# Convolution, token norms and second attention of a hybrid network, rewritten as unrolled, overlapped streams

### Which function is being tuned?

```python
def _prune(x, thresh):
    amax = jnp.max(jnp.abs(x), axis=(2, 3), keepdims=True)
    return jnp.where(amax < thresh, jnp.zeros_like(x), x)
...
    h = lax.conv_general_dilated(x, dw_w, window_strides=(1, 1), padding=((1, 1), (1, 1)), feature_group_count=C_IN, dimension_numbers=dn)
    h = h + dw_b[None, :, None, None]
    h = jax.nn.relu(_bn(h, bn1_g, bn1_b, bn1_m, bn1_v))
    h = _prune(h, DW_THRESH)
    h = lax.conv_general_dilated(h, pw_w, window_strides=(1, 1), padding=((0, 0), (0, 0)), dimension_numbers=dn)
    h = h + pw_b[None, :, None, None]
    h = jax.nn.relu(_bn(h, bn2_g, bn2_b, bn2_m, bn2_v))
    h = _prune(h, PW_THRESH)
...
x = _L0_conv_ref(x, ...)
x = x + _L1_conv_ref(_gn(x), ...)
t = _to_tokens(x)
t = t + _L2_attn_ref(_ln_t(t), L2_attn_Wq, L2_attn_Wk, L2_attn_Wv)   # causal softmax(q k^T / sqrt(128)) v
t = t + _L2_ffn_ref(_ln_t(t), ...)
t = t + _L3_attn_ref(_ln_t(t), ...)
t = t + _L3_ffn_ref(_ln_t(t), ...)
```

### What was edited?

The convolution is unrolled over the batches with two buffers of everything. Four of the nine taps become matmuls with diagonal weights into PSUM; VectorE adds the other five. ScalarE writes the padded image, and VectorE finishes batch b - 1 between the taps and the pruning of batch b.

The token norm is unrolled. TensorE turns in the first three batches ahead and reads the residual itself; VectorE takes the statistics of two batches ahead; ScalarE normalizes half of the tiles. The copies by GpSimd are gone.

The attention becomes one stream of 64 tiles, in each batch in the order 0, 7, 1, 6, 2, 5, 3, 4. TensorE computes the scores of tile g + 2 between the transposes and the products of tile g, and the projections of the next batch are spread over four tiles. The transposed probabilities have two PSUM tensors of one bank each; ScalarE copies the first four blocks and VectorE the rest. The tiles share one output tensor. The masking matmul covers the diagonal block alone. The three functions give their semaphores back at their end, behind a barrier of all engines. The helper `pairs`, unchanged, moves to another place in the file.

```diff
 def layer1_conv(nc, t):
 
     SIDE, PAD = 32, 34
+    PE_TAPS = (0, 1, 2, 3)
+    DVE_TAPS = (4, 5, 6, 7, 8)
...
+        sem = Semaphores(nc, "c_")
+        ctx.callback(sem.give_back)
+
+        pad = [sb(f"pad{i}", [P, PAD, PAD]) for i in range(2)]
+        conv = [sb(f"conv{i}", [P, T]) for i in range(2)]
+        hidden = [sb(f"hidden{i}", [P, T]) for i in range(2)]
+        second = [sb(f"second{i}", [P, T]) for i in range(2)]
+        diag = sb("diag", [P, len(PE_TAPS), P])
+        pw = [sb(f"pw{i}", [P, P]) for i in range(2)]
...
+        taps_ps = [ctx.enter_context(nc.psum_tensor(f"c_taps{i}", [P, 2 * HALF], F32)) for i in range(2)]
+        ps = [ctx.enter_context(nc.psum_tensor(f"c_ps{i}", [P, 2 * HALF], F32)) for i in range(2)]
...
+                for k, n in enumerate(PE_TAPS):
+                    dg = dve.tensor_scalar(diag[:, k, :], t.mat("ident"), t.vec(f"dw{n}"), None, ALU.mult)
+                dg.then_inc(diag_done, 1)
...
+                def taps(b):
+                    cv = conv[b % 2][:, :].rearrange("p (y x) -> p y x", y=SIDE)
+                    for k, n in enumerate(DVE_TAPS):
+                        win = pad[b % 2][:, n // 3:n // 3 + SIDE, n % 3:n % 3 + SIDE]
+                        if k == 0:
+                            dve.wait_ge(padded, b + 1)
+                            dve.wait_ge(tapped, b + 1)
+                            if b >= 2:
+                                dve.wait_ge(hidden_done, b - 1)
+                            before = taps_ps[b % 2][:, :].rearrange("p (y x) -> p y x", y=SIDE)
                         else:
-                            dve.wait_ge(tap, b * 9 + n)
-                            dve.scalar_tensor_tensor(cv, win, t.vec(f"dw{n}"), cv, ALU.mult, ALU.add).then_inc(tap, 1)
-
+                            dve.wait_ge(tap, TAPS * b + k)
+                            before = cv
+                        dve.scalar_tensor_tensor(cv, win, t.vec(f"dw{n}"), before, ALU.mult, ALU.add).then_inc(tap, 1)
...
+                for b in range(B):
+                    taps(b)
+                    if b:
+                        finish(b - 1)
+                    prune(b)
...
+                def put(b):
+                    act.wait_ge(cleared, b % 2 + 1)
+                    if b >= 2:
+                        act.wait_ge(tap, TAPS * (b - 1))
+                        act.wait_ge(tapped, b - 1)
+                    act.activation(pad[b % 2][:, 1:SIDE + 1, 1:SIDE + 1],
+                                   t.resid[:, b * T:(b + 1) * T].rearrange("p (y x) -> p y x", y=SIDE), ACT.Identity,
+                                   bias=t.gshift[:, b:b + 1], scale=t.gscale[:, b:b + 1]).then_inc(padded, 1)
...
+                for b in range(B):
+                    if b:
+                        activate(b - 1)
+                    hide(b)
+                    if b + 2 < B:
+                        put(b + 2)
+                activate(B - 1)
...
+                def taps(b):
+                    pe.wait_ge(padded, b + 1)
+                    if b >= 2:
+                        pe.wait_ge(tap, TAPS * (b - 2) + 1)
                     for h in range(2):
...
+                        for k, n in enumerate(PE_TAPS):
+                            y0 = n // 3 + SIDE // 2 * h
+                            mmt = pe.matmul(taps_ps[b % 2][:, h * HALF:(h + 1) * HALF], diag[:, k, :],
+                                            pad[b % 2][:, y0:y0 + SIDE // 2, n % 3:n % 3 + SIDE],
+                                            start=k == 0, stop=k == len(PE_TAPS) - 1)
+                    mmt.then_inc(tapped, 1)
...
+                def main(b):
+                    pe.wait_ge(kept, b + 1)
+                    if b >= 2:
+                        pe.wait_ge(second_done, 2 * b - 2)
+                    for h in range(2):
+                        pe.matmul(ps[b % 2][:, h * HALF:(h + 1) * HALF], pw[b % 2][:, :],
...
+                for b in range(B):
+                    if b:
+                        main(b - 1)
+                    if b + 1 < B:
+                        taps(b + 1)
+                main(B - 1)
...
     with ExitStack() as ctx:
         def sb(name, shape, dt=F32):
             return ctx.enter_context(nc.sbuf_tensor(tag + name, shape, dt))
...
-        xb = [sb(f"xb{i}", [P, T]) for i in range(2)]
+        sem = Semaphores(nc, tag)
+        ctx.callback(sem.give_back)
+
...
+        mv = [sb(f"mv{i}", [P, NT, 2]) for i in range(2)]
+        std = [sb(f"std{i}", [P, NT]) for i in range(2)]
+        rstd = [sb(f"rstd{i}", [P, NT]) for i in range(2)]
+        shift = [sb(f"shift{i}", [P, NT]) for i in range(2)]
+        turned_in = [ctx.enter_context(nc.psum_tensor(f"{tag}in{i}", [P, NT, P], F32)) for i in range(3)]
+        turned_out = ctx.enter_context(nc.psum_tensor(tag + "out", [P, T], F32))
...
+                def turn_in(b):
+                    if b >= 3:
+                        pe.wait_ge(normed, b - 2)
+                        pe.wait_ge(scaled, b - 2)
+                    for j in range(NT):
+                        c0 = b * T + j * P
+                        tr = pe.transpose(turned_in[b % 3][:, j, :], t.resid[:, c0:c0 + P], t.mat("ident"))
+                    tr.then_inc(turned, 1)
+
+                def turn_out(b):
                     pe.wait_ge(normed, b + 1)
+                    pe.wait_ge(scaled, b + 1)
+                    if b:
+                        pe.wait_ge(stored, b)
                     for j in range(NT):
-                        tr = pe.transpose(turned_in[i][:, j, :], xb[i][:, j * P:(j + 1) * P], t.mat("ident"))
-                    tr.then_inc(turned, 1)
-                    pe.wait_ge(normed, b + 1 + 2)
-                    pe.wait_ge(stored, b + 1)
-                    for j in range(NT):
-                        tr = pe.transpose(turned_out[i][:, j * P:(j + 1) * P], xt[i][:, j, :], t.mat("ident"))
+                        tr = pe.transpose(turned_out[:, j * P:(j + 1) * P], xt[b % 2][:, j, :], t.mat("ident"))
                     tr.then_inc(back, 1)
...
+                for b in range(3):
+                    turn_in(b)
+                for b in range(B):
+                    turn_out(b)
+                    if b + 3 < B:
+                        turn_in(b + 3)
...
+                def norm(b):
+                    i = b % 2
...
+                        dve.wait_ge(back, b - 1)
+                    dve.reciprocal(rstd[i][:, :], std[i][:, :]).then_inc(recip, 1)
                     dve.wait_ge(recip, b + 1)
-                    dve.wait_ge(back, b + 1)
...
+                    for j in range(DVE_TILES):
+                        ts = dve.tensor_scalar(xt[i][:, j, :], turned_in[b % 3][:, j, :], mv[i][:, j, 0:1],
+                                               rstd[i][:, j:j + 1], ALU.subtract, ALU.mult)
                     ts.then_inc(normed, 1)
...
+                for b in range(2):
+                    statistics(b)
+                    aggregate(b)
+                for b in range(B):
+                    norm(b)
+                    if b + 2 < B:
+                        statistics(b + 2)
+                        aggregate(b + 2)
...
+                def scale(b):
+                    i = b % 2
+                    act.wait_ge(moved, b + 1)
...
+                    for j in range(DVE_TILES, NT):
+                        sc = act.activation(xt[i][:, j, :], turned_in[b % 3][:, j, :], ACT.Identity,
+                                            bias=shift[i][:, j:j + 1], scale=rstd[i][:, j:j + 1])
+                    sc.then_inc(scaled, 1)
...
+                for b in range(B):
+                    scale(b)
+                    store(b)
+                    if b + 2 < B:
+                        deviation(b + 2)
 
...
     NEG = -1e30
+
+    ORDER = (0, 7, 1, 6, 2, 5, 3, 4)
+    STEPS = B * NT
+    HB = 4
...
+        sem = Semaphores(nc, "b_")
+        ctx.callback(sem.give_back)
...
+        t_ps = [psum(f"t_ps{i}", HALF) for i in range(2)]
+        o_ps = psum("o_ps", P)
         x_ps = psum("x_ps", HALF)
...
+        def tile(g):
+            return ORDER[g % NT]
+
+        def keys(g):
+            return (tile(g) + 1) * P
+
+        def halves(g, c):
+
+            return g if c == 0 else sum(tile(k) >= HB for k in range(g))
+
+
+        def piece(g):
+            b, p = g // NT + 1, g % NT
+            return (b, p - 2) if b < B and 2 <= p < 6 else None
+
...
+                def scores(g):
+                    b, m = g // NT, tile(g)
+                    pe.wait_ge(q_out, 2 * b + 2)
+                    if g >= 2:
+                        pe.wait_ge(exped, g - 1)
+                    for k0 in range(0, keys(g), HALF):
+                        n = min(HALF, keys(g) - k0)
+                        pe.matmul(s_ps[g % 2][:, k0:k0 + n], q[b % 2][:, m * P:(m + 1) * P],
+                                  t.xn[:, b * T + k0:b * T + k0 + n], start=True, stop=k0 + n < keys(g))
```

(196 more changed lines are left out.)

264 lines of the change are left out of this document (60 added, 204 removed).

### What did one profiled run look like?

How to read it: one execution, slowest core, us unless ns; L and a number is a source line. 1 busy time by engine, 2 the same in 40 slices (tenths; PEclk the granted TensorE clock), 3 DMA queues, 4 the chain that set the end, 5 groups by cost and what they waited for, 6 DMA issues and landing times. The chain is left out here.

```text
span 4896.7 us, 134252 instructions
## 1 busy us (share of the span) xinstructions
PE 3668.0 (75%) x55119; PEld 2319.2 (47%) x55119; DVE 3133.7 (64%) x7733; ACT 1855.0 (38%) x4296; POOL 1135.0 (23%) x1987
## 2 busy tenths in 40 slices
PE   5999999951366663077745799999879999993398
PEld 1222222210244443044432577887547788773366
DVE  7777777747522234233356789999778999983633
ACT  1655555541122210022222566555346655541000
POOL 1000000000000006533310465333235543320000
PEclk6999999975567765599965899999869999995599
DMA  5222222000000011111121000000000000001000
GB/s 119 41 45 44 46 46 45 9 6 0 0 0 0 0 52 43 39 48 47 47 74 47 8 13 8 13 8 6 5 6 11 11 9 8 8 6 41 0 0 34
DMA packets 89291, 121.86 MB, mean 25 GB/s; under 512 B 16020, under 2 KB 59929, under 8 KB 88432
## 3 DMA queue, kind: packets, MB, share of 16 engines
q1 hardware_dynamic: 75632, 90.65, 7.8%
q0 software_dynamic: 13088, 23.06, 1.6%
HBM read 69.65 MB, written 45.04 MB: 23 GB/s over the span
## 5 line engine op out<-in xcount | busy, mean ns | idle before, releaser
L1920 ACT ACTIVATE s_E<-s_Y,s_M 128x9 f32<-128x9 f32 (+38 forms) x2048 | 656.6, 392 | 625.0 <-DVE s_M L1833 623.2
L343 DVE TENSOR_REDUCE half_max<-bm 128x1 f32<-128x512 f32 x1024 | 653.5, 685 | 232.1 <-PE bm L264 227.7
L1734 PE MATMUL g_x<-s_ik,s_iqm 128*32 128x1 f32 (+63 forms) x16384 | 677.3, 280 | 30.7 <-DVE g_o L1816 11.6
L455 ACT ACTIVATE E<-sc 128x1024 f32<-128x1024 f32 x512 | 521.0, 1024 | 362.9 <-PE sc L278 352.4
L1828 DVE SCALAR_TENSOR_TENSOR s_Y<-s_Y,g_x 128x9 f32<-128x9 f32 (+38 forms) x2048 | 578.5, 282 | 47.9 <-DVE s_Y L1828 1.5
L1746 PE MATMUL g_p<-mats,s_E 128*128 128x128 f32 x3072 | 448.9, 283 | 38.0 <-ACT s_E L1920 33.1
L264 PE MATMUL bm<-ks,qs 96*128 96x512 bf16 x1024 | 416.9, 410 | 75.4 <-DVE half_max L343 44.5
L1734 PEld LDWEIGHTS g_x<-s_ik,s_iqm 128*32 128x32 f32 x16384 | 395.1, 116 | 158.1 <-issue 83.2
L1746 PEld LDWEIGHTS g_p<-mats,s_E 128*128 128x128 f32 x3072 | 339.3, 144 | 103.8 <-ACT s_E L1920 58.0
L264 PEld LDWEIGHTS bm<-ks,qs 96*128 96x128 bf16 x1024 | 99.3, 97 | 553.1 <-DVE half_max L343 458.8
L1833 DVE TENSOR_REDUCE s_M<-s_Y 128x4 f32<-128x8 f32 (+56 forms) x512 | 351.1, 686 | 0.3 <-DVE s_Y L1828 0.2
(11 more groups left out here) (355 smaller groups left out, 5639.6 us busy)
## 6 DMA issues: line engine op xcount, KB each, us to landing
d_parts<-parts SPq DMA_DIRECT2D x8, 1536.0 KB, 5.9
qs<-d_parts SPq DMA_DIRECT2D x96, 128.0 KB, 7.9
ks<-d_parts SPq DMA_DIRECT2D x96, 128.0 KB, 11.5
me_xg<-d_xs SPq DMA_DIRECT2D x144, 65.0 KB
mc_yb<-d_ys SPq DMA_DIRECT2D x8, 1024.0 KB
resid<-in_x SPq DMA_DIRECT2D x8, 512.0 KB, 7.9
rden<-d_den POOLq DMA_DIRECT2D x16, 256.0 KB, 4.0
m_w_gu<-in_gate_up SPq DMA_DIRECT2D x1, 4096.0 KB, 12.6
```

The source lines that it names most:

```text
L343: dve.tensor_reduce(half_max[n // SETS % 2][:, idx // 2, idx % 2:idx % 2 + 1], bm[n % 2][:, :], AX_X, ALU.max).then_inc(max_done, 1)
L455: act.activation(E[:, G % 2, h, :], sc[n % 2][:, :], ACT.Exp, scale=0.25).then_inc(exp_done, 1)
L1734: mm = pe.matmul(x_ps[u % 3][32 * b:32 * (b + 1), rho % 2, 0:n + 1], iqm[n // WINDOW % 2][:, b, x0:x0 + D, :], s.ik[:, b, rho, 0:n + 1], s ...
L1920: act.activation(E[:, m % 2, rho, 0:m + 1], Y[:, D * (m % YR) + rho, 1:2 + m], ACT.Exp, bias=M[:, D - 1 + D * m + rho:D + D * m + rho]).th ...
```

### How fast was the old version?

| | before |
|---|---|
| time, median of 3 | 4862.11 us (4853.09 to 4879.02) |
| profiled execution, time | 4898.38 us |
| profiled execution, span | 4896.7 us |
| mean granted TensorE clock | 0.837 |
| TensorE busy | 3668.0 us (75%) |
| VectorE busy | 3133.7 us (64%) |
| ScalarE busy | 1855.0 us (38%) |
| GpSimd busy | 1135.0 us (23%) |

### Did it help?

New time over old: 0.9111, so faster.

The changed kernel takes 4433.11 us (median of 4, 4427.38 to 4435.94) against 4866.17 us beside it: a ratio of 0.9111, with a 95% interval of [0.9087, 0.9134]. The forecast was 4472 us, between 4380 and 4580 us.

What follows compares the result with a forecast made beforehand. The chain of hand-overs, not an engine, was taken to bound the three stages. Savings of 76 (convolution), 108 (norms) and 212 us (attention), less 6 us for barriers, gave 4862 - 390 = 4472 us, between 4380 and 4580.

Steps and rivals of the forecast that it cites:

- 212, 108 and 76 us for the three: Savings claimed for the attention (212 us), the norm in three places (36 us each, 108 us) and the convolution (76 us).
- 6 us for barriers: Whole kernel: 6 us allowed, without a row, for the barriers and taken off the 396 us of summed savings.
- both steps: Attention: the stream keeps TensorE busy, ending its 99 us wait for scaled probabilities, and the clock rises; 256 us, 212 saved.
- TensorE's work at full speed: Attention: TensorE's busy 317 us at clock 0.74 taken as some 235 us of full-speed work, within a 256 us stage.
- taken as 468 us: Attention: length of the stage before the change, from which 256 us was subtracted to give 212 us saved.
- 13 us a batch, 105 us in all: Convolution: time after the change, against 181 us for 8 batches before, so 76 us saved.
- the hand-overs: Convolution: 10 to 11 us a batch left on VectorE after the change, 12.5 us with hand-overs.
- 4.3 us a batch and 44 us for a norm: Norm: VectorE sets the pace at about 4.3 us a batch, 44 us with start and end, against 80 us before.
- The threat named in the prediction: Clock stays at 0.50 (attention 520 us, convolution 160) and late straight-line code eats the norms' gain: about 4893 us; slower had 0.02.

### Why was the prediction right, and where its terms were off?

**The cause.** The kernel went from 4866 to 4433 us because three stages that ran as a chain of hand-overs became streams. The attention gives 246 of 435 us: its stretch went from 474.7 to 228.9 us, and with the old attention put back the kernel took 4685 us, 252 us more. Putting the old norm back in its three places cost 110 us. The convolution's stretch lost 78 us; no run put the whole old convolution back. The forecast was 4472 us, with 212, 108 and 76 us for the three, less 6 us for barriers. The stretches gave 45 us more than these 390 us: 34 us in the attention, 3 us in the norms, 2 us in the convolution, and the 6 us. The medians differ by 2 us less than the stretches, and the forecast started from 4862 and not from 4866 us, which leaves the 39 us between forecast and time. The range that was given, 4380 to 4580 us, is wide enough to hold such errors.

**Attention: more waits than clock.** TensorE was busy 321.7 of 474.7 us before, at a mean granted clock of 0.75, and 207.3 of 228.9 us after, at 0.96. In the row stand the window in us, its length, the busy time (instructions) of TensorE, its weight loads, VectorE, ScalarE and GpSimd, and the clock:

```profile
1203.90:1432.80 228.90, 207.34 (x1282) 157.35 (x1282) 139.05 (x369) 92.00 (x209) 0.73 (x3) 0.96 0.00 1
```

Its idle time fell by 131 us (153.0 to 21.6 us) and its busy time by 114 us. The prediction had both steps, waits that vanish and a clock that rises. A run with useless matmuls tells the two apart. It had the old attention, whose matmuls and waits all stayed, and bf16 matmuls in TensorE's pauses: the granted clock went from 0.74 to 0.98, the busy times of the real matmuls' groups from 352 to 254 us in sum, and the stretch from 477 to 396 us. So the clock gives some 94 to 98 of the 114 us of busy time (94 us by the time in which at least one real matmul ran, 324 against 230 us). The rest was not tried alone; in it are the narrower masking matmul (19.5 us with the fillers, 14.1 us in the changed kernel) and the closer packing of the matmuls. Of the 246 us the clock thus gives some two fifths and the vanished waits more than half. By itself the clock made the old order 81 us faster, with 13 us of the fillers in the way.

TensorE's clock has two levels, 1.2 and 2.4 GHz, and a mean of 0.75 is a mixture of them. The Trainium skill ("TensorE: Matmul & The Clock Gate", section "What's actually happening") says that the throttled state is the default and activity releases it; the run with fillers agrees, 0.74 against 0.98. The same page (section "A second HAM failure mode: psum-queue depth-cycling") tells of a bf16 kernel in which short pauses between groups of matmuls make the clock go back and forth, at a cost in throughput. The old attention shows the same pattern from another cause, TensorE's waits for scaled probabilities and for copies: its granted clock changed its level 77 times in 474.7 us, and 3 times in the 228.9 us of the new one.

**The term that was off: TensorE's work at full speed.** The prediction multiplied 317 us of busy time by the mean clock 0.74 and took some 235 us, which leaves 21 us for waits in its 256 us. Measured are 207 us of busy time and 22 us of waits, 229 us in all: the waits were right and the work was 28 us too high. Another 7 us come from the stretch before, taken as 468 us, from 1332 to 1800 us, while the experts' first transposes come at 1806.7 us. One reason for the high product is that the clock of a window is a mean over its waits too. By the trace of the kernel before, 113 of the 153 us of waits lay at the full clock, but only 120 of the 322 us of work, so the clock over the work alone was 0.69: 322 us are 221 us of full-speed work by it, and 241 us by the mean of 0.75. The last 14 us, from 221 to 207 us, are again the narrower masking matmul and the closer packing.

**What removes the waits.** There were two. For ScalarE's copies of the transposed probabilities TensorE waited 44 us before and 14 us after. Here it helps that TensorE has the scores of tile g + 2 between the transposes and the products of tile g. With these scores issued behind the products, and nothing else altered, the products waited 81.8 us for the copies, the clock fell to 0.91, and the kernel took 4537 us, 103.5 us more.

For scaled probabilities the transposes waited 99 us before and 3.8 us after, and with the scores behind the products still only 1.9 us. So something else removed this wait. The trace of the kernel before shows what it hung on:

```profile
1618.54 1.23 DVE L885 TENSOR_REDUCE b_peak<-b_s_ps 128x1 f32<-128x1024 f32 x1 [8.01 <-PE b_s_ps L849]
...
1620.10 0.69 DVE L895 TENSOR_SCALAR b_prob<-b_prob,b_inv 128x896 f32<-128x896 f32 x1
...
1620.84 1.45 PE L857 MATMUL b_t_ps<-mats,b_prob 128*128 128x128 f32 x7 [2.34 <-DVE b_prob L895]
```

VectorE took the maximum over the scores of tile 7, which TensorE had just written, before it scaled the probabilities of tile 6, and only then could TensorE transpose tile 6. In the changed kernel VectorE scales tile g + 1 before it takes the maximum of tile g + 2, and TensorE has the scores of two tiles ahead. That this order and depth removed the wait is argued from the trace; no run altered them alone, nor the split of the copies between ScalarE and VectorE, the spread projections or the missing copies by GpSimd.

The order of the tiles is not the reason: with the tiles in rising order the attention's stretch was 214 us, shorter by 11 to 14 us than with the mixed order, and the kernel took 4425 us.

**Convolution.** The prediction took 13 us a batch, 105 us in all, and the stretch from the first padded write is 105.4 us. The sum was right by luck, as its parts were not. In the steady part a batch takes 10.75 us (ScalarE begins the hidden layer of successive batches at 1086.14, 1096.89 and 1107.64 us) and VectorE works almost without a pause, 10.72 of 11 us:

```profile
1097.00:1108.00 11.00, 9.10 (x22) 3.87 (x21) 10.72 (x12) 4.18 (x5) 0.00 (x0) 1.00 0.00 0
```

So the hand-overs, for which the prediction added some 2 us a batch, cost nothing there. The rest of the stretch, 19 us, is the start, where VectorE waits 8.5 us for TensorE's first taps, which begin at half clock (0.67 on average from 1059.9 to 1068.4 us), and the end, where the last batch has nothing to overlap with. With all nine taps left on VectorE and the overlap kept, the stretch was 134.4 us against 182.2 us before and 105.4 us after, and the kernel took 4468 us: the overlap, with the padded write on ScalarE, gives 48 us, the four taps on TensorE 29 us.

**Norm.** The prediction took 4.3 us a batch and 44 us for a norm; measured are 40.1 to 41.0 us. VectorE sets the pace with statistics (1.68 us), aggregation (0.64 us) and its half of the normalizing (1.36 us), and the timeline shows one batch every 3.8 us:

```profile
1175.32 1.68 DVE L795 BATCH_NORM_STATS2 n2stats<-n2in 128x6 f32<-128x128 f32 x8
...
1177.88 1.36 DVE L818 TENSOR_SCALAR n2xt<-n2in,n2mv,n2rstd 128x128 f32<-128x128 f32 x4
...
1179.16 1.68 DVE L795 BATCH_NORM_STATS2 n2stats<-n2in 128x6 f32<-128x128 f32 x8
```

That is the 5.2 us that VectorE worked for a batch before, less the 1.3 us of normalizing that ScalarE took over; the prediction gave no reason for its 4.3 us above these 3.9 us. Eight batches of 3.8 us leave 10 us for start and end, as the prediction had it.

**Barriers, straight-line code, other stages.** The 6 us allowed for barriers need no place of their own: the five changed stretches, barriers included, give 435 us, and the medians differ by 433 us. What the barriers cost inside the stretches was not measured. The threat named in the prediction, a clock that stays low together with straight-line code that comes late, which would have given 4893 us, did not come; the clock of the attention is 0.96, and the norms gave their 37 us each. No run tried the unrolled code against a loop of the same order, so what straight-line code costs by itself was not tried and stays open. The experts' stage is 27.6 us shorter in the profile after than in the one before, but with the old attention put back it is nearly as short (686.7 against 684.2 us), and the profiled execution of before was 32 us over its own median: this is no part of the gain.

### What carries over to other kernels?

A wait of TensorE can be paid twice, once as idle time and once through the clock of the matmuls beside it: price a stream of small matmuls by its idle time plus its work at the full clock, and take that work from a run or a stretch at full clock. Busy time multiplied by the mean clock of the window is not that work, as the mean covers the waits too. Filling TensorE's pauses with matmuls whose results nobody reads prices the clock by itself. To remove the waits, look at each one: the wait for another engine's copy shrank because TensorE had work of a later tile exactly there, and the wait for the softmax of a tile hung on another engine that turned to the next tile first. Which tile comes next mattered far less than having one there. When stages stand one behind the other, the gain of a rewritten stage is what its own stretch loses, and stretches are better compared than spans of single profiled executions, as untouched stages can differ by tens of microseconds between two of them.

### What did the runs show of the hardware?

Adding 132 us of useless matmuls to a stretch of 477 us made it 81 us shorter, because the granted clock rose from 0.74 to 0.98. In the attention before, the clock changed its level 77 times in 475 us, and its mean over the window, 0.75, was not the clock of the matmuls: over the 322 us in which TensorE was busy it was 0.69, since 113 of the 153 us of waits lay at the full clock. Untouched code scatters between profiled executions: the first padded write of the convolution came between 1057.8 and 1074.4 us in the eight profiles, behind the same stages.
